# LayerNorm rows moved from VectorE to ScalarE and GpSimd, small gate products to GpSimd, gate logits issued earlier

## The chip, the cores and the metric

One core of one Trainium2 chip runs the whole kernel in one launch. The metric is device time in microseconds (us), the median of three runs.

## What is computed

The input is 16 colour images of 256x256 floats. Each image becomes one sequence of 256 tokens (its rows) with 256 features (its columns):

```
h = edge(x)                                  # grey, two 3x3 Scharr filters, abs, sum / 2
h = h + mixer(layernorm(h))                  # Mamba-like: in-projection, gates, rotated B and C,
                                             # decay-weighted scores over 256 tokens, 8 heads, out-projection
h = h + ffn(layernorm(h))                    # shared FFN + top-2 of 8 experts, hidden 1024, gates from xn @ gate_w.T
layernorm(v) = (v - mean(v)) / sqrt(var(v) + 1e-5)
```

In the mixer each token has, per head, dt = softplus, tr = sigmoid(trap) = 0.5 tanh(trap/2) + 0.5, alpha = exp(A dt), gamma = tr dt, beta = (1 - tr) dt alpha.

## The kernel before

There are three blocks: a short setup, the mixer over the 16 images (to about 577 us), and the expert block (routing, shared FFN, experts). The change touches the mixer block only.

In the mixer the five engines each run a list of named pieces, one list entry per engine that has a part in it. The order is written out by hand in `ORDER` (L362), and it is the same for all engines: each engine walks `ORDER` in every step, and runs the pieces that it owns, in order, with semaphore waits between engines. One step carries four images at once: stage A pieces (grey, edge filter, first LayerNorm) work on the image two ahead, stage B pieces (projections, gates, rotation) on the next, stage C pieces (scores, outputs of the heads) on the current one, stage D pieces (out-projection result, second LayerNorm, gate logits) on the one before. Steps -2 to 2 and 13 to 16 are written out, the middle ones run in a loop of two steps per pass. So 14 steps or so carry the full load.

The heads go in four pairs j = 0 to 3. For pair j, `k{j}` on TensorE spreads the decay row (L985) and makes the scores (L993, L995), on ScalarE makes the decays (L559, L560), and on GpSimd masks them with an affine select (L629). `f{j}` on VectorE adds the unrotated scores in PSUM (L788), `m{j}` multiplies scores by masked decay (L798), and `y{j}` on TensorE makes the outputs from that (L966 to L968). `y1` and `y3` on VectorE finish half of the heads' output (L809, L811).

The pieces that the change touches:

- `t2` (VectorE, L823) makes `hout`, the image's h after the mixer. `ln2` takes its mean and variance (L654, L658). `n2` on GpSimd makes rstd with an add and a power (L589, L591, 128x2 each). `n2` on VectorE subtracts the mean and multiplies by rstd, 128x256 twice (L664, which the first LayerNorm uses as well), to `xn`.
- `t3`: TensorE transposes `xn` (L1040), ScalarE copies the result to `xnT` (L573), SyncE stores `hout` and `xn`.
- `lg`: TensorE makes the gate logits with eight f32 matmuls of 8 columns (L1048) into PSUM bank R1, and VectorE copies them out (L837). `th` on TensorE (L953 to L956, the cumulated rotation angles) writes the same bank, so it waits for that copy.
- `pb` on VectorE: the angles' rows (L723), the decay in two halves (L729, L731), then `tr`, `gam`, `omb`, `bet` (L733, L736, L738, L742, 128x16 each). `pb` on GpSimd copies the decay's halves (L638). `xg` and `xb` on GpSimd use gam and bet (L604, L611).
- `t1` on TensorE transposes the gated output (L1017), behind `y3` on VectorE.

The lines that order the logits before the change:

```python
ORDER = [..., "t3", "y2", "k3", "f3", "m3", "pc", "z0", "cg", "lg", "w", "y3", "xg", "xb", "xi", "th", "t1", ...]
```

Of the kernel before, what the change touches and what calls it, by code (L numbers as in the profile page):

```python
# [24 lines left out]
ACT = mybir.ActivationFunctionType  # L25
ALU = mybir.AluOpType
# [98 lines left out]
def kept_memory(a, m):  # L125

    small = lambda n: a.take(2 * n, F32).rearrange("p (m n) -> p m n", m=2)
    m["wg"] = a.take(KC * NE, F32).rearrange("p (k e) -> p k e", k=KC)
    m["halfs"] = a.take(2, F32)
    m["ximg"] = a.take(6 * W, F32).rearrange("p (c m w) -> p c m w", c=3, m=2)  # L130
    m["xt"] = [m["ximg"][:, r] for r in range(2)]
    m["hout"] = a.take(2 * W, F32).rearrange("p (m w) -> p m w", m=2)
    m["xn"] = a.take(2 * W, F32).rearrange("p (m w) -> p m w", m=2)
    m["xnT"] = a.take(2 * W, F32).rearrange("p (k t) -> p k t", k=KC)
    m["stat2"], m["mv2"], m["rs2"] = small(6), small(2), small(1)


def mixer_memory(a, m):
# [162 lines left out]
def mixer_block(nc, m, x, w_ffn):  # L301
    with ExitStack() as ctx:
        sem = lambda n: ctx.enter_context(nc.semaphore(n))
# [7 lines left out]
        s_hout, s_xnout = sem("h_stored"), sem("xn_stored")  # L311
# [11 lines left out]
        s_tr, s_gam, s_omb, s_bet = sem("trap"), sem("gamma"), sem("one_minus"), sem("beta")  # L323
# [13 lines left out]
        s_h, s_h0 = sem("h_done"), sem("residual_kept")  # L337
        s_st2, s_mv2, s_eps2, s_rs2, s_xn = (sem(n) for n in (
            "ln2_stats", "ln2_mean_var", "ln2_eps", "ln2_rstd", "xn_done"))
        s_nt, s_ntc, s_lg, s_lgc = sem("xnT_psum"), sem("xnT_sbuf"), sem("logits_psum"), sem("logits_sbuf")  # L340
        s_on = sem("waits_parted")
        s_w1, s_w2 = sem("ffn_hi_done"), sem("ffn_lo_done")

        def alone(eng):


            eng.sem_inc(s_on, 1)

        def wait(eng, s, v):

            if not isinstance(v, int) or v > 0:
                eng.wait_ge(s, v)
# [6 lines left out]

        ORDER = ["k0", "m0", "t2", "turn", "dx", "ln2", "uT", "h0", "f1", "n2", "y0", "k1", "grey", "m1", "pa", "wv", "greyv", "sp",  # L362
                 "y1", "split", "k2", "f2", "m2", "pb", "px", "halo", "t3", "y2", "k3", "f3", "m3", "pc", "z0", "cg", "lg", "w",
                 "y3", "xg", "xb", "xi", "th", "t1", "sin", "conv", "z1", "bt", "ln1", "f0", "u"]
        STAGE = {n: "A" for n in ("grey", "greyv", "split", "halo", "conv", "ln1", "u")}
        STAGE.update({n: "C" for n in ("k0", "k1", "k2", "k3", "f1", "f2", "f3", "m0", "m1", "m2", "m3", "y0", "y1", "y2", "y3",
                                       "w", "t1", "dx")})
        STAGE.update({n: "D" for n in ("t2", "ln2", "n2", "t3", "lg", "wv")})

        def program(eng, pieces):  # L370


            def step(s, p):
                for name in ORDER:
                    if name not in pieces:
                        continue
                    ahead = {"A": 2, "B": 1, "C": 0, "D": -1}[STAGE.get(name, "B")]
                    if isinstance(s, int) and not 0 <= s + ahead < NIMG:
                        continue
                    if name in ("ln2", "n2", "t3", "lg") and isinstance(s, int) and s == NIMG:  # L380
                        continue
                    if name in ("grey", "greyv", "split", "halo") and isinstance(s, int) and s == -2:
                        continue
                    pieces[name](s + ahead, (p + ahead) % 2)

            for s in range(-2, 3):
                step(s, s % 2)
            with eng.Fori(1, NIMG // 2 - 2) as j:
# [62 lines left out]
        def _(act):  # L451
# [112 lines left out]
            def t1(b, p):  # L564
                for mt in range(2):
                    act.wait_ge(s_ot, 2 * b + mt + 1)
                    A(m["ogT"][0][:, mt], (YB, CB)[mt][:, :].rearrange("p (c t) -> p c t", c=4), ACT.Copy,
                      scale=S_GATED).then_inc(s_oh, 1)

            def t3(b, p):  # L570
                act.wait_ge(s_nt, b + 1)
                wait(act, s_lg, b)
                A(m["xnT"], R1[:, :].rearrange("p (k t) -> p k t", k=KC), ACT.Copy).then_inc(s_ntc, 1)  # L573

            act.wait_ge(m["s_wi"], 64)
            for hi, w32 in m["hi_parts"]:
                A(hi, w32, ACT.Copy, scale=S_W).then_inc(m["s_hi"], 1)
            program(act, dict(grey=grey, split=split, conv=conv, h0=h0, uT=uT, w=w, pa=pa, pb=pb, pc=pc, px=px, cg=cg, z0=z(0),
                              z1=z(1), th=th, sin=sin, t1=t1, t3=t3,
                              **{f"k{j}": pair(j) for j in range(4)}))  # L580

        @block.gpsimd
        def _(pool):
            g = nc.gpsimd

            def rstd(mv, rs, eps, s_in, s_mid, s_out, b):
                pool.wait_ge(s_in, b + 1)
# [45 lines left out]
            def pb(b, p):  # L633

                pool.wait_ge(s_pl, b + 1)
                alone(pool)
                t = m["pc4"][p]
                g.tensor_copy(t[:, :, LO_AT:LO_ROWS], t[:, :, 0:NH]).then_inc(s_pcd, 1)  # L638

            def n2(b, p):  # L640
                rstd(m["mv2"], m["rs2"], EPS, s_mv2, s_eps2, s_rs2, b)

            program(pool, dict(pb=pb, ln1=ln1, xg=xg, xb=xb, dx=dx, n2=n2, **{f"k{j}": pair(j) for j in range(4)}))

        @block.vector
        def _(dve):
# [72 lines left out]
            def pb(b, p):  # L719
                dt = m["sp"][:, :, 0:NH]  # L720
                nw(s_ta, b)

                TT(m["qf"].rearrange("p (m h r) -> p m h r", m=2, h=NH),  # L723
                   m["tan"].rearrange("p m (o r) -> p m o r", o=1).to_broadcast([P, 2, NH, R]),
                   dt.rearrange("p m (h o) -> p m h o", o=1).to_broadcast([P, 2, NH, R]), ALU.mult).then_inc(s_q, 1)
                nw(s_pd, b)
                wait(dve, s_row, b - 1)
                hi, lo = (t[:, :, 0:NH] for t in m["pc"][p])
                TS(hi, m["pd"], S_Q, None, ALU.mult).then_inc(s_ph, 1)  # L729
                nw(s_ph, b)  # L730
                STT(lo, m["pd"], S_Q, hi, ALU.mult, ALU.subtract).then_inc(s_pl, 1)  # L731
                nw(s_tt, b)
                TS(m["tr"], m["ttr"], 0.5, 0.5, ALU.mult, ALU.add).then_inc(s_tr, 1)  # L733
                nw(s_tr, b)
                wait(dve, s_xg, 2 * b)
                TT(m["gam"], m["tr"], dt, ALU.mult).then_inc(s_gam, 1)  # L736
                nw(s_gam, b)
                TT(m["omb"], dt, m["gam"], ALU.subtract).then_inc(s_omb, 1)  # L738
                nw(s_omb, b)
                nw(s_al, b)  # L740
                wait(dve, s_xb, 2 * b)
                TT(m["bet"], m["omb"], m["dec1"], ALU.mult).then_inc(s_bet, 1)  # L742

            def pc(b, p):
                nw(s_qh, b)
# [73 lines left out]
            def t2(b, p):  # L819
                dve.wait_ge(s_op, b + 1)  # L820
                nw(s_h0, b)
                wait(dve, s_hout, 16 * b)
                STT(m["hout"], R3[:, :].rearrange("p (m w) -> p m w", m=2), 1.0 / (S_OG * S_W), m["h0"][p],  # L823
                    ALU.mult, ALU.add).then_inc(s_h, 1)

            def ln2(b, p):
                dve.wait_ge(s_h, b + 1)
                moments(m["hout"], m["stat2"], m["mv2"], s_st2, s_mv2, b)

            def n2(b, p):  # L830
                wait(dve, s_xnout, 16 * b)
                wait(dve, s_nt, b)
                normed(m["hout"], m["xn"], m["mv2"], m["rs2"], s_rs2, s_xn, b)

            def lg(b, p):
                dve.wait_ge(s_lg, b + 1)
# [3 lines left out]
            for n, (lo, w32, hi) in enumerate(m["low_parts"]):  # L840
                dve.wait_ge(m["s_hi"], n + 1)
                STT(lo, w32, S_W, hi, ALU.mult, ALU.subtract).then_inc(s_lo, 1)
            program(dve, dict(greyv=grey, split=split, ln1=ln1, u=u, uT=uT, wv=w, pa=pa, sp=sp, pb=pb, pc=pc, cg=cg, th=th, bt=bt, xi=xi, t1=t1, t2=t2, ln2=ln2, n2=n2, lg=lg, y1=lambda b, p: half(b, p, 0),
                              y3=lambda b, p: half(b, p, 1), **{f"f{j}": full(j) for j in range(4)},
                              **{f"m{j}": masked(j) for j in range(4)}))

# [845 lines left out]
```

## Time and profile before

| | |
|---|---|
| median of 3 runs | 1204.02 us (1199.0 to 1208.4) |
| the profiled execution's own time | 1203.07 us |
| its span in the profile | 1201.1 us |
| mean granted TensorE clock | 0.973 |
| TensorE busy | 1130.2 us, 94% |
| VectorE busy | 764.4 us, 64% |
| ScalarE busy | 693.7 us, 58% |
| GpSimd busy | 477.4 us, 40% |

The span is what the profiler saw from the first to the last instruction, 2 us less than the execution's own time. Busy shares are means over the mixer and the expert block, which have different limits. A busy TensorE is not one at its peak, since matmuls overlap and their ends are modelled. The granted clock is 1.0 at 2.4 GHz and 0.5 at 1.2 GHz.

### The profile page before, as it was taken

How to read it: one execution, taken by the hardware profiler on the slowest of the kernel's cores; microseconds unless marked ns; L12 is line 12 of the kernel's file. 1: busy time of each engine (PE TensorE's matmuls, PEld its weight loads, DVE VectorE, ACT ScalarE, POOL GpSimd, SP SyncE). 2: the span in 40 equal slices, each digit the busy share in tenths (PEclk: the TensorE clock that was granted, in tenths of full speed). 3: DMA queues.
4: the chain of work that ended last, by engine and by line, in shares of the span. 5: the costliest groups of instructions: out<-in, count | busy, mean ns of one | idle time of the engine just before them, and what ended most of it. 6: DMA issues, size and time to landing. Idle time of an engine off the chain costs nothing.

```text
span 1201.1 us, 29008 instructions
## 1 busy us (share of the span) xinstructions
PE 1130.2 (94%) x9822; PEld 970.6 (81%) x9823; DVE 764.4 (64%) x1458; ACT 693.7 (58%) x1305; POOL 477.4 (40%) x531
## 2 busy tenths in 40 slices
PE   2799999999999999997889999999999999999998
PEld 1577787777787777776679898899989998999897
DVE  5699999999988899995486543344334333433342
ACT  2677677677666667763457745445544554455443
POOL 0233344433334333442047751445444544454421
PEclk9899999999999999996789999999999999999999
DMA  5112222122222222211235521233223322332225
GB/s 197 45 45 80 80 81 66 54 74 79 61 78 62 79 79 79 72 53 36 98 104 198 199 82 51 40 51 51 44 45 52 52 44 45 52 52 43 53 45 176
DMA packets 61969, 89.42 MB, mean 74 GB/s; under 512 B 8736, under 2 KB 52304, under 8 KB 61856
## 3 DMA queue, kind: packets, MB, share of 16 engines
q1 hardware_dynamic: 44254, 66.08, 17.3%
q0 software_dynamic: 17072, 20.61, 10.6%
q10 hardware_dynamic: 594, 2.09, 0.5%
q8 instruction: 29, 0.48, 0.2%
q14 instruction: 20, 0.16, 0.0%
HBM read 56.86 MB, written 26.88 MB: 70 GB/s over the span
## 4 chain that ended last, share of the span: by engine, by line
PE 49%; DVE 2%; ACT 1%; issue 0%; DVEq 0%
PE bank L296 16%; PE bank L298 16%; PE bank L297 16%; PE bank L1530 2%; ACT scratch L1377 0%; DVE scratch L1422 0%; DVE scratch L1437 0%; ACT scratch L1382 0%; DVE scratch L1429 0%; ACT L1377 0%; ACT scratch L1372 0%; DVE ffn_hi L1131 0%; DVE ffn_hi L1092 0%; DVE ffn_hi L1089 0%; DVE ffn_hi L1154 0%
## 5 line engine op out<-in xcount | busy, mean ns | idle before, releaser
L1377 ACT ACTIVATE scratch<-bank 128x512 f32<-128x512 f32 x220 | 130.8, 595 | 262.0 <-PE bank L298 244.7
L298 PE MATMUL bank<-scratch,ffn_lo 128*128 128x256 f16 x1008 | 277.8, 276 | 0.0
L1429 DVE SCALAR_TENSOR_TENSOR scratch<-scratch 128x512 f16<-128x512 f32 x220 | 152.4, 695 | 173.8 <-ACT scratch L1382 173.8
L296 PE MATMUL bank<-scratch,ffn_hi 128*128 128x256 f16 x880 | 241.7, 275 | 4.4 <-DVE scratch L1422 4.3
L296 PE MATMUL bank<-ffn_hi,scratch 128*128 (+1 forms) x880 | 241.1, 274 | 4.5 <-DVE scratch L1437 4.5
L297 PE MATMUL bank<-scratch,ffn_hi 128*128 128x256 f16 x880 | 241.7, 275 | 0.0
L297 PE MATMUL bank<-ffn_lo,scratch 128*128 (+1 forms) x880 | 241.1, 274 | 0.0
L298 PE MATMUL bank<-ffn_hi,scratch 128*128 (+1 forms) x880 | 241.1, 274 | 0.0
L1338 POOL DMA_INDIRECT h_sum<-scratch x78 | 125.6, 1610 | 207.0 <-DVE scratch L1444 195.2
L296 PE MATMUL bank<-scratch 128*128 128x256 f16 (+3 forms) x512 | 143.5, 294 | 25.8 <-PEq L187 16.7
L298 PE MATMUL bank<-scratch 128*128 128x256 f16 (+3 forms) x512 | 144.6, 293 | 0.0
L297 PE MATMUL bank<-scratch 128*128 128x256 f16 (+3 forms) x512 | 144.5, 293 | 0.0
L1382 ACT ACTIVATE scratch<-scratch 128x512 f16<-128x512 f32 x220 | 138.6, 630 | 8.9
L1444 DVE TENSOR_SCALAR scratch<-bank,scratch 128x256 f32<-128x256 f32 x78 | 34.2, 480 | 128.3 <-PE bank L298 128.3
L298 PEld LDWEIGHTS bank<-scratch,ffn_lo 128*128 (+1 forms) x1008 | 99.8, 99 | 12.6
L1331 POOL DMA_INDIRECT scratch<-x_rows,scratch x78 | 78.9, 1012 | 54.5 <-issue 22.6
L296 PEld LDWEIGHTS bank<-scratch,ffn_hi 128*128 (+1 forms) x880 | 86.7, 99 | 16.0 <-DVE scratch L1422 3.3
L296 PEld LDWEIGHTS bank<-ffn_hi,scratch 128*128 128x128 f16 x880 | 86.5, 98 | 14.7 <-issue 5.0
L297 PEld LDWEIGHTS bank<-scratch,ffn_hi 128*128 (+1 forms) x880 | 86.7, 99 | 10.5
L298 PEld LDWEIGHTS bank<-ffn_hi,scratch 128*128 128x128 f16 x880 | 86.6, 98 | 10.4
L297 PEld LDWEIGHTS bank<-ffn_lo,scratch 128*128 128x128 f16 x880 | 86.5, 98 | 10.3
L1350 POOL DMA_INDIRECT slot_table<-scratch x64 | 70.5, 1102 | 52.8 <-DVE scratch L1160 33.6
(216 smaller groups left out, 2377.7 us busy)
## 6 DMA issues: line engine op xcount, KB each, us to landing
scratch<-in_x SPq DMA_DIRECT2D x16, 768.0 KB, 5.4
scratch<-in_w_ffn SPq DMA_DIRECT2D x16, 640.0 KB, 5.0
ffn_lo<-in_w_ffn SPq DMA_DIRECT2D x16, 512.0 KB, 3.6
h_sum<-scratch SPq DMA_DIRECT2D x29, 256.0 KB, 4.1
ffn_hi<-ffn_hi SPq DMA_DIRECT2D x16, 448.0 KB, 3.4
x_rows<-scratch SPq DMA_DIRECT2D x16, 256.0 KB, 5.4
scratch<-x_rows SPq DMA_DIRECT2D x16, 256.0 KB
scratch<-h_sum SPq DMA_DIRECT2D x16, 256.0 KB, 2.8
```

Source lines behind the costliest of these rows:

```text
L296: pe.matmul(out, a[0], b[0], start=start, stop=False, skip_group_check=True)
L297: pe.matmul(out, a[0], b[1], start=False, stop=False, skip_group_check=True)
L298: return pe.matmul(out, a[1], b[0], start=False, stop=stop, skip_group_check=True)
L1331: pool.indirect_dma_start(xt[i % 2][:, h, :], None, m["xd"], col(ids, 2 * (i - S1) + h)).then_inc(s_xg[i % 2], 16)
L1338: pool.indirect_dma_start(m["h_dram"], col(ids, 2 * (i - S1) + h), ysb[i % 2][:, h, :], None, compute_op=ALU.add).then_inc(s_add, 16)
L1350: pool.indirect_dma_start(m["sd"], col(m["slots"][k], t), m["pairs"][:, t, k, :], None).then_inc(s_pairs, 16)
L1377: A(hs[n % 2], H[n][:, :], ACT.Silu, scale=inv1).then_inc(s_silu, 1)
L1382: A(hT[r][0][:, 2 * n:2 * n + 2, :], hs[n % 2].rearrange("p (c t) -> p c t", c=2), ACT.Copy, scale=S_FH).then_inc(s_hh, 1)
L1429: STT(hT[r][1][:, c, :], hs[n % 2].rearrange("p (c t) -> p c t", c=2), S_FH, hT[r][0][:, c, :], ALU.mult, ALU.subtract).then_inc(s_hl, 1)
L1444: last = v_.tensor_scalar(ysb[r][:, h, :], Y[:, h * W:(h + 1) * W], gate[:, bass.ds(2 * i - (2 * S1 - h), 1)], None, ALU.mult)
L1530: last = nc.tensor.transpose(TX[:, k * T + mt * P:k * T + (mt + 1) * P], xt[r][:, mt, k * P:(k + 1) * P], m["ident"])
```

## The change

1. The second LayerNorm's rows. VectorE's `n2` goes. GpSimd's `n2` makes, behind rstd, `nb2 = -mean * rstd` with two more operations of 128x2. A new piece `nx` on ScalarE writes `xn = hout * rs2 + nb2`, two activations of 128x256 with scale and bias from memory. It stands behind `grey` in the order. `t2` on VectorE now also waits until the previous image's `xn` is made.
2. `tr`, `gam`, `omb` and `bet` move from VectorE's `pb` to GpSimd's `pb`, behind its copy, each waiting for the one before.
3. `lg` on TensorE moves from behind `cg` to right behind `k3`. VectorE's copy of the logits becomes a piece of its own, `lgc`, behind `m3` and ahead of `pc`.

```diff
-        ORDER = [..., "f1", "n2", "y0", "k1", "grey", "m1", "pa", ...,
+        ORDER = [..., "f1", "n2", "y0", "k1", "grey", "nx", "m1", "pa", ...,
-                 ..., "t3", "y2", "k3", "f3", "m3", "pc", "z0", "cg", "lg", "w",
+                 ..., "t3", "y2", "k3", "lg", "f3", "m3", "lgc", "pc", "z0", "cg", "w",
...
+            def nx(b, p):                                  # ScalarE
+                act.wait_ge(s_nb2, b + 1)
+                wait(act, s_xnout, 16 * b)
+                wait(act, s_nt, b)
+                for mt in range(2):
+                    A(m["xn"][:, mt, :], m["hout"][:, mt, :], ACT.Identity, scale=m["rs2"][:, mt, :],
+                      bias=m["nb2"][:, mt, :]).then_inc(s_xn, 1)
...
                 g.tensor_copy(t[:, :, LO_AT:LO_ROWS], t[:, :, 0:NH]).then_inc(s_pcd, 1)      # GpSimd, pb
+                dt = m["sp"][:, :, 0:NH]
+                pool.wait_ge(s_sp, b + 1)
+                alone(pool)
+                pool.wait_ge(s_tt, b + 1)
+                alone(pool)
+                g.tensor_scalar(m["tr"], m["ttr"], 0.5, 0.5, ALU.mult, ALU.add).then_inc(s_tr, 1)
+                pool.wait_ge(s_tr, b + 1)
+                g.tensor_tensor(m["gam"], m["tr"], dt, ALU.mult).then_inc(s_gam, 1)
+                pool.wait_ge(s_gam, b + 1)
+                g.tensor_tensor(m["omb"], dt, m["gam"], ALU.subtract).then_inc(s_omb, 1)
+                pool.wait_ge(s_omb, b + 1)
+                alone(pool)
+                pool.wait_ge(s_al, b + 1)
+                g.tensor_tensor(m["bet"], m["omb"], m["dec1"], ALU.mult).then_inc(s_bet, 1)
...
             def n2(b, p):                                  # GpSimd
                 rstd(m["mv2"], m["rs2"], EPS, s_mv2, s_eps2, s_rs2, b)
+                g.tensor_scalar(m["nb2"], m["mv2"][:, :, 0:1], -1.0, None, ALU.mult).then_inc(s_nm2, 1)
+                pool.wait_ge(s_nm2, b + 1)
+                alone(pool)
+                pool.wait_ge(s_rs2, b + 1)
+                g.tensor_tensor(m["nb2"], m["nb2"], m["rs2"], ALU.mult).then_inc(s_nb2, 1)
...
-                nw(s_tt, b)                                # VectorE, pb
-                TS(m["tr"], m["ttr"], 0.5, 0.5, ALU.mult, ALU.add).then_inc(s_tr, 1)
-                nw(s_tr, b)
-                wait(dve, s_xg, 2 * b)
-                TT(m["gam"], m["tr"], dt, ALU.mult).then_inc(s_gam, 1)
-                nw(s_gam, b)
-                TT(m["omb"], dt, m["gam"], ALU.subtract).then_inc(s_omb, 1)
-                nw(s_omb, b)
-                nw(s_al, b)
-                wait(dve, s_xb, 2 * b)
-                TT(m["bet"], m["omb"], m["dec1"], ALU.mult).then_inc(s_bet, 1)
...
                 wait(dve, s_hout, 16 * b)                  # VectorE, t2
+                wait(dve, s_xn, 2 * b)
...
-            def n2(b, p):                                  # VectorE
-                wait(dve, s_xnout, 16 * b)
-                wait(dve, s_nt, b)
-                normed(m["hout"], m["xn"], m["mv2"], m["rs2"], s_rs2, s_xn, b)
```

`alone(eng)` only adds 1 to a semaphore that nobody waits for, to part two waits.

## Rows read from the trace of the kernel before

**Rows 1.** The page: busy us, share of the span and instructions by engine.
```profile
PE 1130.2 (94%) x9822; PEld 970.6 (81%) x9823; DVE 764.4 (64%) x1458; ACT 693.7 (58%) x1305; POOL 477.4 (40%) x531
```

**Rows 2.** Timeline, VectorE: start us, us, line, operation; first, seventh, twelfth of L823.
```profile
89.01 0.68 DVE L823 SCALAR_TENSOR_TENSOR scratch<-bank,scratch 128x512 f32<-128x512 f32 x1
...
282.81 0.68 DVE L823 SCALAR_TENSOR_TENSOR scratch<-bank,scratch 128x512 f32<-128x512 f32 x1
...
452.84 0.68 DVE L823 SCALAR_TENSOR_TENSOR scratch<-bank,scratch 128x512 f32<-128x512 f32 x1
```

**Rows 3.** Windows: PE, PEld, DVE, ACT, POOL busy; granted clock; DMA. One stretch, then five.
```profile
270.10:273.50 3.40, 3.40 (x37) 3.16 (x36) 3.37 (x5) 1.52 (x4) 0.86 (x1) 1.00 0.45 116
302.30:305.70 3.40, 3.29 (x20) 2.57 (x21) 2.77 (x3) 0.08 (x1) 1.12 (x2) 0.50 0.51 121
...
438.90:442.20 3.30, 3.30 (x21) 2.81 (x19) 2.12 (x3) 0.66 (x2) 0.43 (x1) 0.50 0.62 165
```

**Rows 4.** Timeline, TensorE, the step before 282.81, at full clock; idle before in brackets.
```profile
262.14 0.43 PE L966 MATMUL bank<-ffn_hi,ffn_lo 128*128 128x64 f32 x2 [0.57 <-DVE ffn_lo L798]
...
267.22 1.06 PE L1048 MATMUL bank<-scratch 128*128 128x8 f32 x8
...
269.94 0.27 PE L953 MATMUL bank<-scratch 128*128 128x256 f16 x1 [0.27 <-DVE scratch L837]
...
271.69 1.04 PE L1017 MATMUL bank<-scratch,ffn_lo 128*128 128x128 f32 x8
```

**Rows 5.** Timeline, TensorE, the next step (VectorE L823 at 282.81).
```profile
302.41 0.37 PE L953 MATMUL bank<-scratch 128*128 128x256 f16 x1 [0.27 <-DVE scratch L837]
...
305.76 1.04 PE L1017 MATMUL bank<-scratch,ffn_lo 128*128 128x128 f32 x8
```

**Rows 6.** Timeline, VectorE, the same step as rows 4.
```profile
253.82 0.82 DVE L664 TENSOR_SCALAR scratch<-scratch 128x256 f32<-128x256 f32 x2
254.56 0.54 DVE L798 TENSOR_TENSOR ffn_lo<-bank,ffn_hi 128x384 f32<-128x384 f32 x1
...
263.98 0.17 DVE L742 TENSOR_TENSOR ffn_lo<-ffn_lo,ffn_hi 128x16 f32<-128x16 f32 x1
264.70 1.03 DVE L788 TENSOR_TENSOR bank<-bank,scratch 128x384 f32<-128x384 f32 x2 [0.55 <-PE bank L995]
265.64 0.55 DVE L798 TENSOR_TENSOR ffn_lo<-bank,ffn_hi 128x384 f32<-128x384 f32 x1
...
270.55 0.95 DVE L811 TENSOR_TENSOR ffn_lo<-ffn_lo,ffn_hi 128x512 f32<-128x512 f32 x1
```

**Rows 7.** Timeline, GpSimd, the same step.
```profile
252.91 0.71 POOL L591 TENSOR_TENSOR scratch<-scratch 128x2 f32<-128x2 f32 x1
253.58 0.41 POOL L629 TENSOR_SCALAR_AFFINE_SELECT ffn_hi<-ffn_hi 128x256 f32<-128x256 f32 x1
...
263.61 0.21 POOL L638 COPY ffn_lo<-ffn_lo 128x32 f16<-128x32 f16 x1 [2.66 <-DVE ffn_lo L731]
265.02 0.41 POOL L629 TENSOR_SCALAR_AFFINE_SELECT ffn_hi<-ffn_hi 128x256 f32<-128x256 f32 x1 [1.20 <-ACT ffn_hi L560]
```

**Rows 8.** Groups by line and shape, GpSimd, whole span: count, busy us, mean ns.
```profile
L620 POOL TENSOR_TENSOR ffn_hi<-ffn_hi,scratch 128x512 f32<-128x512 f32 x32 | 32.7, 1042 | 0.0
...
L591 POOL TENSOR_TENSOR scratch<-scratch 128x2 f32<-128x2 f32 x31 | 22.2, 715 | 2.6
```

**Rows 9.** Timeline, ScalarE, the same step.
```profile
255.78 0.23 ACT L490 ACTIVATE scratch<-scratch 128x32 f32<-128x32 f32 x1 [1.65 <-DVE scratch L706]
...
262.84 0.60 ACT L573 ACTIVATE scratch<-bank 128x512 f32<-128x512 f32 x1
```

**Rows 10.** Groups by line and shape, ScalarE, 88 to 545 us.
```profile
L559 ACT ACTIVATE ffn_lo<-bank,ffn_lo 128x256 f32<-128x256 f32 x56 | 26.6, 474 | 0.0
...
L504 ACT ACT_TABLE_LOAD x14 | 18.0, 1283 | 0.3
...
L468 ACT ACTIVATE scratch<-bank 128x256 f32<-128x256 f32 x26 | 10.0, 383 | 21.2 <-PE bank L864 21.1
```

More of the change, by code:

```diff
@@ L134, in kept_memory @@
     m["xnT"] = a.take(2 * W, F32).rearrange("p (k t) -> p k t", k=KC)
-    m["stat2"], m["mv2"], m["rs2"] = small(6), small(2), small(1)
+    m["stat2"], m["mv2"], m["rs2"], m["nb2"] = small(6), small(2), small(1), small(1)
 def mixer_memory(a, m):
@@ L339, in mixer_block @@
             "ln2_stats", "ln2_mean_var", "ln2_eps", "ln2_rstd", "xn_done"))
+        s_nm2, s_nb2 = sem("ln2_minus_mean"), sem("ln2_bias")
         s_nt, s_ntc, s_lg, s_lgc = sem("xnT_psum"), sem("xnT_sbuf"), sem("logits_psum"), sem("logits_sbuf")
@@ L352, in wait @@
                 eng.wait_ge(s, v)
-        ORDER = ["k0", "m0", "t2", "turn", "dx", "ln2", "uT", "h0", "f1", "n2", "y0", "k1", "grey", "m1", "pa", "wv", "greyv", "sp",
-                 "y1", "split", "k2", "f2", "m2", "pb", "px", "halo", "t3", "y2", "k3", "f3", "m3", "pc", "z0", "cg", "lg", "w",
+        ORDER = ["k0", "m0", "t2", "turn", "dx", "ln2", "uT", "h0", "f1", "n2", "y0", "k1", "grey", "nx", "m1", "pa", "wv", "greyv", "sp",
+                 "y1", "split", "k2", "f2", "m2", "pb", "px", "halo", "t3", "y2", "k3", "lg", "f3", "m3", "lgc", "pc", "z0", "cg", "w",
                  "y3", "xg", "xb", "xi", "th", "t1", "sin", "conv", "z1", "bt", "ln1", "f0", "u"]
@@ L367, in mixer_block @@
                                        "w", "t1", "dx")})
-        STAGE.update({n: "D" for n in ("t2", "ln2", "n2", "t3", "lg", "wv")})
+        STAGE.update({n: "D" for n in ("t2", "ln2", "n2", "nx", "t3", "lg", "lgc", "wv")})
         def program(eng, pieces):
@@ L379, in step @@
                         continue
-                    if name in ("ln2", "n2", "t3", "lg") and isinstance(s, int) and s == NIMG:
+                    if name in ("ln2", "n2", "nx", "t3", "lg", "lgc") and isinstance(s, int) and s == NIMG:
                         continue
@@ L578, in _ @@
             program(act, dict(grey=grey, split=split, conv=conv, h0=h0, uT=uT, w=w, pa=pa, pb=pb, pc=pc, px=px, cg=cg, z0=z(0),
-                              z1=z(1), th=th, sin=sin, t1=t1, t3=t3,
+                              z1=z(1), th=th, sin=sin, t1=t1, t3=t3, nx=nx,
                               **{f"k{j}": pair(j) for j in range(4)}))
@@ L842, in _ @@
                 STT(lo, w32, S_W, hi, ALU.mult, ALU.subtract).then_inc(s_lo, 1)
-            program(dve, dict(greyv=grey, split=split, ln1=ln1, u=u, uT=uT, wv=w, pa=pa, sp=sp, pb=pb, pc=pc, cg=cg, th=th, bt=bt, xi=xi, t1=t1, t2=t2, ln2=ln2, n2=n2, lg=lg, y1=lambda b, p: half(b, p, 0),
+            program(dve, dict(greyv=grey, split=split, ln1=ln1, u=u, uT=uT, wv=w, pa=pa, sp=sp, pb=pb, pc=pc, cg=cg, th=th, bt=bt, xi=xi, t1=t1, t2=t2, ln2=ln2, lgc=lg, y1=lambda b, p: half(b, p, 0),
                               y3=lambda b, p: half(b, p, 1), **{f"f{j}": full(j) for j in range(4)},
```

## The prediction

> **What bounds the kernel now.** I read the page first. TensorE is busy 94% of the span and VectorE 64% [rows 1], but the change lies in the mixer block alone, so the shares of the whole say little. What matters is the time of one step there. I took the start of VectorE's L823, which runs once a step. The first seven starts lie 193.80 us apart, so 32.30 us a step; the next five steps take 170.03 us, 34.01 us each [rows 2]. The same instructions run in both, so something other than the work costs 1.71 us a step in five steps.
>
> The windows say what. In each of those five steps the granted clock is 0.50, the 1.2 GHz level, for some 3.4 us, from just before `th`; three of the windows are not shown and read the same. In the same place of the step before them it is 1.00, 2.4 GHz [rows 3]. The timeline of TensorE shows the price at the spot: from the first matmul of `th` to the first transpose of `t1` it takes 269.94 to 271.69, 1.75 us, at full clock, and 302.41 to 305.76, 3.35 us, at half clock, 1.60 us more [rows 4, 5]. What did the engine do before the clock fell? It ran `cg` (small matmuls), then the eight logit matmuls with 8 columns each, 1.06 us in which the array has next to nothing to stream, then the small ones of `y3`, and then it sat idle 0.27 us, released by VectorE's copy of the logits, L837 [rows 4, 5]. That is the thinnest stretch of the step, and the only place where the clock falls in the full steps. It falls in some steps and not in others with the same work, so this stretch is near the edge.
>
> Next, the waits at full clock. I follow the step of rows 4 backwards from `th`: L837 on VectorE stands behind `pc` and `cg`, and those behind `m3` at 265.64 and `f3` at 264.70. `f3` waited 0.55 us for TensorE's scores of `k3` [rows 6], these come behind `y2`, and `y2` waited 0.57 us for `m2` on VectorE [rows 4]. `m2` stands behind an unbroken run on VectorE that begins ahead of `m1` at 254.56 [rows 6]. So the step goes over VectorE from `m1` to `m2`, over TensorE for `y2` and `k3`, over VectorE from `f3` to `y3`, and over TensorE's `t1` and what follows. Neither engine alone is the bound; both are nearly full, and a saving counts only inside its own part of this chain.
>
> **Part 1, the LayerNorm rows.** VectorE loses 0.82 us (L664, 253.82) right ahead of `m1` [rows 6], inside the chain. But `m1` also needs GpSimd's mask of pair 1, and that stands behind `n2` on GpSimd: L591 from 252.91, the mask from 253.58 to 253.99 [rows 7]. It was ready 0.57 us before `m1` began. Now two more small operations are queued ahead of it. An operation of this size that does not take a power lasts about 0.21 us (the copy L638), and 0.1 us is the semaphore between two that depend on each other; I take 0.3 us for the first and 0.25 us for the second, 0.55 us in all. The first mask ends at 254.54, `m1` begins at about 254.65 with 0.1 us for the hand-over, against 254.56 before. So the 0.82 us are given to a wait of the same length: **+0.1 us a step, taken as 0**. No row shows a multiply of 128x2 on GpSimd. Its bounds are 0.21 us (L638) [rows 7] and 0.715 us (L591, a power) [rows 8]; I take 0.25 us, since a multiply of 128x512, 256 times as wide, costs only 1.04 us (L620) [rows 8], so the 0.715 us must be the power.
>
> ScalarE gains two activations. With immediates 256 columns cost 0.383 us (L468), with one operand from memory 0.474 us (L559) [rows 10]; with two I take 0.56 us, 1.1 us for both. They start at about 254.25, once `nb2` is there, and end at about 255.4. ScalarE idles there for 1.65 us, from 254.13 until L490 at 255.78 [rows 9]. So they are covered with 0.4 us to spare; behind them are queued ScalarE's `pa` and through it VectorE's `sp`. Their first reader, `t3` on TensorE, stands just ahead of `y2` at 262.14 [rows 4], SyncE's two stores later still: cost 0. VectorE's new wait in `t2` is for an event 30 us old: cost 0.
>
> **Part 2, the four gate products.** VectorE loses 4 operations that end at 264.15 (L742) and then waits 0.55 us for `k3`'s scores [rows 6]. `f3` cannot begin earlier than TensorE allows, so the saving becomes a longer wait: 0. GpSimd has the room: its copy L638 ends at 263.82 and the next mask begins at 265.02 after 1.20 us of idle time [rows 7]. Four dependent operations of 0.21 to 0.25 us with 0.1 us between them take about 1.35 us, so the mask starts some 0.15 us late, ends at 265.6 and `m3`, at 265.64 before, begins at most 0.1 us late: 0 to +0.1 us a step. Their readers on GpSimd (`xg`, `xb`) stand behind that mask anyway.
>
> A rule speaks against parts 1 and 2. The trace has GpSimd at 1.04 us for 512 columns with two inputs [rows 8]. The Trainium skill (GPSIMD Engine Reference, Engine selection) sends elementwise work to VectorE and has GpSimd about 2 times slower with two inputs. By that factor on VectorE's 0.17 us (L742) [rows 6] each of the four two-input products (one in `n2`, three in `pb`) would be 0.35 us instead of 0.25 us, 0.4 us a step, and the sum below some 5.6 us higher, near 1200 us.
>
> **Part 3, the logits.** The eight matmuls keep their 1.06 us on TensorE; they move from between `cg` and `y3` to between `k3` and `z0`. `z0` and `cg` come 1.06 us later, `y3` at the same time. `cg` now ends where the logits ended, at 268.28 [rows 4]; ScalarE copies its results for VectorE's part ahead of `y3`, and I bound that delay by 0 and 0.2 us and take 0. VectorE's copy is made before `pc`, so L809 and L811 stay where they are; the copy only changes place. The logits now need `xnT` earlier: ScalarE's copy L573 ends at 263.44 [rows 9], and `k3` on TensorE ends just before `f3` at 264.70 [rows 6], so nothing waits for it. `th` loses its wait: 0.27 us of idle time [rows 4]. What is late next? `t1` needs `y3` of VectorE, L811, which ends at 271.50 [rows 6], and `t1` began at 271.69 [rows 4]. So at full clock at most 0.1 to 0.2 us of the gain are left, and they pay for the 0.1 us of parts 1 and 2.
>
> What it does for the clock is the larger thing. The thinnest stretch is broken up: the logit matmuls are 3 us away from `th`, full 512-column matmuls of `z0` lie between, and the wait ahead of `th` is gone. The new neighbourhood of the logit matmuls is the 0.57 us wait, `y2`, `k3`, then they: also thin, but longer and with dense 256-column matmuls in between. I expect the falls of the clock in the full steps to go.
>
> **The sum.** At full clock 14 steps x (0.1 + 0.1 - 0.15) is under 1 us: 0. The clock: 5 x 1.71 = 8.5 us less. From the profiled execution's own time, 1203.07 us, that is 1194.5 us. The median of three before is 1204.02 us, so it had about as many falls, and the lowest, 1199.0 us, would be an execution with two to three; with none it makes 1194 to 1195.5. I take **1195 us**. The tail of the mixer (from 545 us) keeps its order and its half clock: 0. The time moves by 0.7%, and 1% is about what a measurement of this kernel can tell from no change.
>
> **The rivals.**
> (a) The clock falls elsewhere. For it: the wait ahead of `y2` stays and the logit matmuls now follow close behind. Then the five falls stay, only at `z0`: 1203 us, and 1211 us with ten falls. Against it: between the wait and the logits lies more dense work than `cg` and `y3` had.
> (b) VectorE's relief counts. It sheds 0.82 + 4 x 0.2 = 1.6 us of a 32.3 us step. If the mask is earlier than I think, `m1` to `m2` moves up and the 0.57 us ahead of `y2` [rows 4] go: 14 x 0.57 = 8 us more, 1187 us. For it: VectorE is nearly full. Against: the mask's time above.
> (c) Slower: GpSimd's small two-input operations cost what L591 costs, 0.715 us. Then the mask of pair 1 starts 0.46 us later still, and the chain of `pb` takes 3 x 0.46 = 1.4 us more, both on the step's chain through `m1` and `m3`: 14 x (0.1 + 0.46 + 0.1 + 1.4) = 29 us, 1195 + 29 = 1224 us. It decides from a price p at which 4(p - 0.25) + 0.2 eats the 8.5 us: 0.61 us a step, p = 0.35 us; slower by 1% needs 20.5 us, p = 0.57 us. Against it is the 1.04 us for 512 columns.
> (d) The change does not do what it says: the Identity activation makes ScalarE load a table ahead of `nx` and another behind it, 1.28 us each (L504 [rows 10]), of which 0.4 us fit the rest of its idle time. Of the other 2.2 us I let 0.5 us a step reach VectorE through `sp`: 1195 + 7 = 1202 us; if all do, 1226 us. Against it: the plain copies and scalings here cause no load of their own.
>
> **How the numbers follow.** Forecast (clock falls gone, the rest even) 0.53, with its own range 1190 to 1200. (a) 0.14, (b) 0.19, (c) 0.06, (d) 0.03, the rest 0.05 spread. The range takes in (b) below with a little more, since the sum of two small savings per step could reach 0.9 us (12 us), and (a) above: 1183 to 1207. Faster by over 1% means under 1192.0 us: all of (b) and a quarter of the forecast, 0.34. Slower by over 1% is over 1216 us: (c), 0.06. The rest, 0.60, is within 1%.
>
> **What would show it.** Right: no window of 0.50 around `th` between 90 and 540 us, L823 every 32.2 to 32.4 us in all full steps, `th` right behind `y3` with no wait on L837, a new wait of 0.2 to 0.4 us on TensorE ahead of `t1`; VectorE idle about 0.7 us ahead of `m1` and 1.3 us ahead of `f3`; `y2` still waiting 0.5 us and more for `m2`. Wrong: small GpSimd operations above 0.35 us, windows of 0.50 at `z0`, a table load ahead of `nx`, or a step below 32 us.

## The result, and the profile after

The changed kernel takes 1201.25 us (median of 20 runs, 1195.47 to 1202.17), the kernel before 1203.81 us (20 runs, 1195.88 to 1208.40). The ratio is 0.9971, with a 95% interval of 0.9959 to 0.9983: 0.3% faster, where I had said 0.7%. The profiled executions differ by the same amount: a span of 1198.3 us against 1201.1 us, 2.8 us less.

The page of the changed kernel, busy us, share and instructions by engine, answers to [rows 1]:

```profile
PE 1127.1 (94%) x9822; PEld 967.3 (81%) x9823; DVE 741.2 (62%) x1364; ACT 711.8 (59%) x1335; POOL 496.0 (41%) x625
```

VectorE is busy 23 us less, ScalarE and GpSimd 18 and 19 us more. Of the 23 us hardly anything arrives at the end.

VectorE's line that runs once a step is L841 now. Timeline of the changed kernel, first, seventh, fourteenth and last start, for [rows 2]:

```profile
91.90 0.68 DVE L841 SCALAR_TENSOR_TENSOR scratch<-bank,scratch 128x512 f32<-128x512 f32 x1
...
286.56 0.68 DVE L841 SCALAR_TENSOR_TENSOR scratch<-bank,scratch 128x512 f32<-128x512 f32 x1
...
513.48 0.68 DVE L841 SCALAR_TENSOR_TENSOR scratch<-bank,scratch 128x512 f32<-128x512 f32 x1
...
573.68 0.69 DVE L841 SCALAR_TENSOR_TENSOR scratch<-bank,scratch 128x512 f32<-128x512 f32 x1 [3.83 <-PE bank L298]
```

And the same line of the kernel before, fourteenth and last start, which the prediction does not use:

```profile
517.63 0.68 DVE L823 SCALAR_TENSOR_TENSOR scratch<-bank,scratch 128x512 f32<-128x512 f32 x1
...
576.50 0.69 DVE L823 SCALAR_TENSOR_TENSOR scratch<-bank,scratch 128x512 f32<-128x512 f32 x1 [3.69 <-PE bank L298]
```

These split the 2.8 us. The thirteen steps from the first to the fourteenth start take 421.6 us against 428.6 us: 7.0 us gained. The first start comes at 91.90 us against 89.01 us: 2.9 us lost. The last two steps take 60.2 us against 58.9 us: 1.3 us lost. Behind that, both need 624.6 us.

The windows say where the clock was low. Columns as in [rows 3]: PE, PEld, DVE, ACT, POOL busy, granted clock, DMA share, GB/s. Changed kernel, two stretches of the first steps, one from the logits through `th` in a full step, one of the last steps:

```profile
47.50:50.50 3.00, 3.00 (x17) 2.06 (x15) 1.93 (x2) 1.36 (x3) 0.00 (x0) 0.51 0.58 206
57.50:64.00 6.50, 6.38 (x41) 5.53 (x40) 2.94 (x7) 2.99 (x7) 3.03 (x5) 0.50 0.01 3
300.90:307.70 6.80, 6.80 (x61) 5.61 (x60) 6.47 (x11) 5.34 (x10) 6.03 (x8) 1.00 0.23 66
538.50:545.00 6.50, 5.50 (x28) 4.24 (x29) 2.75 (x5) 1.55 (x5) 2.83 (x4) 0.50 0.00 1
```

The full steps run at 1.00 throughout, also those that are not shown. The falls there (a fall is a stretch in which the granted clock is 0.50) are gone, as forecast. But the clock is at 0.50 twice in the first steps, for some 10 us, where the kernel before has none between 40 and 300 us, and once more at 538 us, for 6.8 us, where the kernel before has 3.4 us (at 544 us). The kernel before, both places:

```profile
40.00:300.00 260.00, 244.58 (x2119) 200.31 (x2117) 238.79 (x489) 185.06 (x391) 100.92 (x153) 1.00 0.23 70
544.70:548.10 3.40, 3.40 (x18) 2.42 (x18) 1.95 (x4) 0.78 (x3) 2.82 (x4) 0.50 0.00 0
```

TensorE in a full step and, first row, in the first steps, for [rows 4, 5] (idle before in brackets):

```profile
46.31 0.27 PE L296 MATMUL bank<-scratch 128*128 128x256 f16 x1 [3.54 <-issue]
...
298.48 0.43 PE L979 MATMUL bank<-ffn_hi,ffn_lo 128*128 128x64 f32 x2 [0.83 <-DVE ffn_lo L815]
...
300.94 1.06 PE L1061 MATMUL bank<-scratch 128*128 128x8 f32 x8
...
305.85 0.27 PE L966 MATMUL bank<-scratch 128*128 128x256 f16 x1
...
307.91 1.09 PE L1030 MATMUL bank<-scratch,ffn_lo 128*128 128x128 f32 x8
```

`th` (L966) follows `y3` without a wait. `y2` (L979) waits 0.83 us for `m2`, no less than before. TensorE is idle 3.54 us in one piece ahead of the edge filter of image 1 (46.31). In the kernel before the same idle time is cut in two, 1.24 us ahead of `th`, then `th`, then 2.33 us:

```profile
43.72 0.28 PE L953 MATMUL bank<-scratch 128*128 128x256 f16 x1 [1.24 <-DVE ffn_hi L748]
...
47.98 0.27 PE L296 MATMUL bank<-scratch 128*128 128x256 f16 x1 [2.33 <-issue]
```

VectorE, ScalarE and GpSimd in the same full step, for [rows 6], [rows 9] and [rows 7]:

```profile
290.81 0.56 DVE L815 TENSOR_TENSOR ffn_lo<-bank,ffn_hi 128x384 f32<-128x384 f32 x1 [0.81 <-POOL ffn_hi L638]
...
297.88 0.54 DVE L815 TENSOR_TENSOR ffn_lo<-bank,ffn_hi 128x384 f32<-128x384 f32 x1
...
301.05 1.03 DVE L805 TENSOR_TENSOR bank<-bank,scratch 128x384 f32<-128x384 f32 x2 [1.27 <-PE bank L1008]
...
306.78 1.08 DVE L828 TENSOR_TENSOR ffn_lo<-ffn_lo,ffn_hi 128x512 f32<-128x512 f32 x1
```

```profile
290.55 1.10 ACT L576 ACTIVATE scratch<-scratch 128x256 f32<-128x256 f32 x2 [0.46 <-POOL scratch L669]
292.05 0.23 ACT L491 ACTIVATE scratch<-scratch 128x32 f32<-128x32 f32 x1 [0.40 <-DVE scratch L734]
```

```profile
288.96 0.71 POOL L600 TENSOR_TENSOR scratch<-scratch 128x2 f32<-128x2 f32 x1
289.76 0.25 POOL L665 TENSOR_SCALAR scratch<-scratch 128x2 f32<-128x2 f32 x1
290.19 0.19 POOL L669 TENSOR_TENSOR scratch<-scratch 128x2 f32<-128x2 f32 x1 [0.18 <-POOL scratch L665]
290.37 0.41 POOL L638 TENSOR_SCALAR_AFFINE_SELECT ffn_hi<-ffn_hi 128x256 f32<-128x256 f32 x1
...
299.95 0.21 POOL L647 COPY ffn_lo<-ffn_lo 128x32 f16<-128x32 f16 x1 [2.65 <-DVE ffn_lo L759]
300.21 0.20 POOL L653 TENSOR_SCALAR ffn_hi<-ffn_hi 128x16 f32<-128x16 f32 x1
300.50 0.22 POOL L655 TENSOR_TENSOR ffn_lo<-ffn_hi,scratch 128x16 f32<-128x16 f32 x1
300.80 0.22 POOL L657 TENSOR_TENSOR ffn_lo<-scratch,ffn_lo 128x16 f32<-128x16 f32 x1
301.29 0.22 POOL L661 TENSOR_TENSOR ffn_lo<-ffn_lo,ffn_hi 128x16 f32<-128x16 f32 x1 [0.28 <-POOL ffn_lo L657]
301.48 0.41 POOL L638 TENSOR_SCALAR_AFFINE_SELECT ffn_hi<-ffn_hi 128x256 f32<-128x256 f32 x1
```

VectorE's `m1` (290.81) waited 0.81 us for the mask, the length of the LayerNorm rows that it no longer does. `f3` (301.05) waited 1.27 us for TensorE. `y3` (L828) ends at 307.86, just ahead of `t1` on TensorE (307.91). On ScalarE the two activations of `nx` take 1.10 us, and 0.40 us of idle time are left behind them. On GpSimd the mask starts 1.41 us after the power (288.96 to 290.37), where it was 0.67 us.

### The profile page after: what moved, and what is told of

The parts are those of the page before. It is cut to its first block, busy times and chain, and to the rows that moved or that the text cites. A ratio compares the mean times of both kernels' runs of the same rounds, so it can differ in the third digit from the quotient of the medians.

```text
span 1198.3 us, 29095 instructions
## 1 busy us (share of the span) xinstructions
PE 1127.1 (94%) x9822; PEld 967.3 (81%) x9823; DVE 741.2 (62%) x1364; ACT 711.8 (59%) x1335; POOL 496.0 (41%) x625
## 3 DMA queue, kind: packets, MB, share of 16 engines
HBM read 56.86 MB, written 26.88 MB: 70 GB/s over the span
## 4 chain that ended last, share of the span: by engine, by line
PE 49%; DVE 2%; ACT 1%; issue 0%; DVEq 0%
PE bank L296 16%; PE bank L297 16%; PE bank L298 16%; PE bank L1543 2%; ACT scratch L1390 0%; DVE scratch L1435 0%; DVE scratch L1450 0%; ACT scratch L1395 0%; DVE scratch L1442 0%; ACT L1390 0%; ACT scratch L1385 0%; DVE ffn_hi L1144 0%; DVE ffn_hi L1102 0%; DVE ffn_hi L1105 0%; DVE ffn_hi L1101 0%
## 5 line engine op out<-in xcount | busy, mean ns | idle before, releaser
L1457 DVE TENSOR_SCALAR scratch<-bank,scratch 128x256 f32<-128x256 f32 x78 | 34.1, 478 | 128.0 <-PE bank L298 128.0
```

Of the source, the lines that this page charges most:

```text
L1457: last = v_.tensor_scalar(ysb[r][:, h, :], Y[:, h * W:(h + 1) * W], gate[:, bass.ds(2 * i - (2 * S1 - h), 1)], None, ALU.mult)
```

## The experiments

Each kernel has one profile, so "full step", falls and first start are those of one execution, while the median is over 4 to 20. Each comparison is with the kernel before in the same session: its median is 1204.34 us beside the first four, 1203.80 us beside the next four, 1203.99 us beside the last four. "Full step" is the mean of the thirteen steps between the first and the fourteenth start of the VectorE line that makes h.

| kernel | median us | ratio, 95% interval | full step | falls in full steps | first start |
|---|---|---|---|---|---|
| before (profile) | 1203.81 | | 32.97 | 5 | 89.01 |
| changed (profile) | 1201.25 | 0.9971 (0.9959 to 0.9983) | 32.43 | 0 | 91.90 |
| part 3 alone | 1196.43 | 0.9940 (0.9917 to 0.9963) | 32.26 | 0 | 90.21 |
| part 1 alone | 1215.40 | 1.0096 (1.0062 to 1.0129) | 33.64 | 9 | 93.38 |
| part 2 alone | 1197.31 | 0.9955 (0.9929 to 0.9981) | 32.48 | 1 | 92.20 |
| parts 1 and 2 | 1217.72 | 1.0115 (1.0075 to 1.0156) | 33.91 | 11 | 93.31 |
| changed kernel again | 1201.29 | 0.9975 (0.9959 to 0.9992) | 32.43 | 0 | 93.31 |
| masks first | 1181.80 | 0.9825 (0.9808 to 0.9842) | 31.57 | 0 | 93.14 |
| first steps filled | 1194.68 | 0.9924 (0.9911 to 0.9938) | 32.41 | 0 | 88.03 |
| parts 2 and 3 | 1196.67 | 0.9935 (0.9921 to 0.9948) | 32.25 | 0 | 91.96 |
| parts 1 and 2, copy earlier | 1200.51 | 0.9965 (0.9947 to 0.9984) | 32.43 | 0 | 88.88 |
| masks first, gates back | 1184.12 | 0.9844 (0.9811 to 0.9876) | 31.52 | 0 | 90.12 |
| masks first, first steps filled | 1181.57 | 0.9827 (0.9789 to 0.9865) | 31.56 | 0 | 88.30 |
| the same, last step filled | 1178.25 | 0.9792 (0.9766 to 0.9818) | 31.57 | 0 | 87.96 |

**Part 3 alone.**

```diff
-  "k3", "f3", "m3", "pc", "z0", "cg", "lg", "w"
+  "k3", "lg", "f3", "m3", "lgc", "pc", "z0", "cg", "w"
```

> Only part 3: the logit matmuls behind the scores of pair 3, their copy behind m3; LayerNorm rows and gate products stay on VectorE. Theory A (the thin stretch of logits, y3 and the wait ahead of th makes the clock fall): no window at 0.50 in the full steps, th without its wait on the copy, 32.3 us a step as the kernel before has at full clock, and a time of 1196 to 1201 us, depending on falls in the first steps. Theory B (the falls went because VectorE was relieved or because the step got another length): falls stay, some steps at 34 us, 1203 us.

1196.43 us. Its timeline, first and fourteenth start:

```profile
90.21 0.68 DVE L823 SCALAR_TENSOR_TENSOR scratch<-bank,scratch 128x512 f32<-128x512 f32 x1
...
509.56 0.68 DVE L823 SCALAR_TENSOR_TENSOR scratch<-bank,scratch 128x512 f32<-128x512 f32 x1
```

No fall in the full steps, 32.26 us each. Theory A holds for part 3: by itself it does what the whole change does there, and it is faster than the whole change by nearly 5 us. (The window of 3.4 us at 0.50 that it has in the first steps, at 59 us, is one fall where the changed kernel has two.)

**Part 1 alone.** The diff of part 1 as in the change, the other two parts left out.

> Only part 1: LayerNorm rows on ScalarE, -mean*rstd on GpSimd; gate products on VectorE, logits in their old place. Theory A: falls of the clock ahead of th as before (some steps at 34 us), steps at full clock 32.3 to 32.45 us, with VectorE idle 0.5 to 0.8 us ahead of m1 for the mask: 1203 to 1206 us. Theory B: no falls in the full steps, 1196 to 1201 us.

1215.40 us, slower than I expected from either theory: the falls are as before in kind, but they come in nine steps in a row. TensorE's `th` in the first of them, with its wait, then the windows of the first and the ninth:

```profile
243.07 0.27 PE L963 MATMUL bank<-scratch 128*128 128x256 f16 x1 [0.28 <-DVE scratch L847]
```

```profile
243.20:246.30 3.10, 3.10 (x21) 2.42 (x20) 2.54 (x3) 0.00 (x0) 0.89 (x1) 0.52 0.34 96
516.80:519.80 3.00, 3.00 (x19) 2.44 (x18) 2.02 (x2) 0.23 (x1) 0.33 (x1) 0.50 0.92 308
```

So part 1 alone costs 1%, most of it through the clock: a step with a fall takes 34.0 to 34.2 us, and falls once begun repeat to the end of the full steps. In the kernel before they came in five steps and stopped. The four falls more make some 7 of the 12.6 us between the two spans (1213.7 against 1201.1 us). The first start, behind two falls in the first steps, is 4.4 us later (93.38 us).

**Part 2 alone.** The diff of part 2 as in the change.

> Only part 2: the four gate products on GpSimd. Theory A: falls ahead of th as before, steps at full clock 32.3 to 32.4 us, VectorE idle 1.3 us ahead of f3: 1203 to 1205 us. Theory B (VectorE's relief takes the falls away): no falls in the full steps, 1196 to 1201 us.

1197.31 us, which is theory B's time. But its profile has both the wait ahead of `th` and one fall in the full steps (34.50 us, the third step), and its other full steps take 32.2 to 32.5 us as before. So VectorE's relief is worth nothing at full clock; what part 2 changed is how often the clock falls, in the twelve executions as well (1195.3 to 1201.3 us). The trace shows that it falls once and does not repeat, not why. That stays open.

**Parts 1 and 2.** The changed kernel with this line of its order undone:

```diff
-  "k3", "lg", "f3", "m3", "lgc", "pc", "z0", "cg", "w"
+  "k3", "f3", "m3", "pc", "z0", "cg", "lg", "lgc", "w"
```

> Parts 1 and 2 with the logits in their old place. Theory A: the falls ahead of th are back in a third to a half of the full steps, so 1203 to 1207 us, slower than the changed kernel. Theory B: as the changed kernel, 1196 to 1201 us, all full steps at 32.4 us.

1217.72 us with eleven falls. Theory A's direction, and more than its size. Against the changed kernel, part 3 is worth 16 us here.

**Parts 1 and 2, with only the copy earlier.** It separates the two halves of the thin stretch.

```diff
-  "pc", "z0", "cg", "lg", "lgc", "w"
+  "pc", "z0", "lgc", "cg", "lg", "w"
```

> Parts 1 and 2 with the logit matmuls in their old place ahead of y3, but VectorE's copy of them ahead of its part of cg instead of behind it, so that th waits for it no longer (or less). It tells apart the two halves of the thin stretch. If the wait of 0.3 us is needed for the fall: no falls in the full steps, 1196 to 1202 us. If the eight thin matmuls are enough by themselves: falls in most full steps, 34 us each, 1210 to 1218 us.

1200.51 us, no fall in the full steps. TensorE's logits and `th`, then VectorE's first start, its copy, its fourteenth start:

```profile
300.56 1.06 PE L1061 MATMUL bank<-scratch 128*128 128x8 f32 x8
...
302.84 0.27 PE L966 MATMUL bank<-scratch 128*128 128x256 f16 x1
...
88.88 0.68 DVE L841 SCALAR_TENSOR_TENSOR scratch<-bank,scratch 128x512 f32<-128x512 f32 x1
...
302.32 0.16 DVE L850 COPY scratch<-bank 128x16 f32 x1
...
510.47 0.68 DVE L841 SCALAR_TENSOR_TENSOR scratch<-bank,scratch 128x512 f32<-128x512 f32 x1
```

The logits are still ahead of `y3`. The copy starts at 302.32 and `th` (302.84) follows `y3` without a wait. 0.3 us of idle time, eleven falls or none: the wait is needed for the fall, the thin matmuls alone do not make it. The converse was not run: no kernel keeps the wait and moves the thin matmuls away. The nearest row is `y2`'s wait in the changed kernel, 0.83 us (298.48) and thus longer, with no fall behind it. This profile's execution took 1195.20 us and has no window at 0.50 between 40 and 530 us. With the same full steps as the changed kernel (32.43 us) it is 5 to 7 us shorter than the changed kernel's two profiled executions, 3.0 and 4.4 us of that by its first start.

**The changed kernel again.**

> The changed kernel as it is, for more draws: its 20 times lie in two groups, about 1196 us at a mean clock of 0.980 and about 1201 us at 0.974. Theory: the groups differ by falls of the clock in the first steps (at 47 and 57 us in its profile), not by the full steps. Then a draw of the lower group shows full steps of 32.4 us as in the other, and fewer windows at 0.50 before 70 us. Rival: the groups differ in the full steps.

Six of seven times are 1200.9 to 1202.3 us at a clock of 0.974, one is 1195.49 us at 0.980. The profiled one is of the upper group (1201.81 us): falls from 49 and 59 us, full steps as in the first draw. No profile shows the lower group itself, so the theory is not settled here; the copy-earlier kernel's profile, without falls in the first steps, is the nearest to it.

**First steps filled.**

```diff
 def conv(b, p):                      # TensorE
+    if isinstance(b, int) and b == 1:
+        fill(14)                     # 14 matmuls 128x512 f16 into bank YB, which nobody reads yet
 ...
 def turn(b, p):
+    if isinstance(b, int) and b == 1:
+        fill(8)
```

> The changed kernel with 14 and 8 matmuls that nobody reads in TensorE's two long waits of the first steps, ahead of the edge filter of image 1 and the transposes of image 1. Theory A (TensorE's idle 3.5 us ahead of that filter makes the clock fall, and that is where the upper group of the changed kernel loses its 5 us): no windows at 0.50 between 40 and 70 us, first L841 near 88.5 us instead of 91.9, all times near 1196 us. Rival (the groups have another cause): two groups as before, 1196 and 1201 us.

1194.68 us, all five times 1193.2 to 1196.1 us. First and fourteenth start:

```profile
88.03 0.68 DVE L841 SCALAR_TENSOR_TENSOR scratch<-bank,scratch 128x512 f32<-128x512 f32 x1
...
509.38 0.68 DVE L841 SCALAR_TENSOR_TENSOR scratch<-bank,scratch 128x512 f32<-128x512 f32 x1
```

The falls of the first steps are gone, the first start comes 3.9 us earlier, the full steps stay at 32.41 us, and there is one group of times. So of the 6.0 us between the spans of the two profiled executions (1198.3 and 1192.3 us) most are lost in the first steps. Another 1.2 us come from the last two steps, where nothing was filled: the fall at 538 us is 3.4 us long again instead of 6.8 us. Why is open.

**Parts 2 and 3 without part 1.**

> Parts 2 and 3 without part 1: LayerNorm rows stay on VectorE. Theory A (part 1 only lengthens the step by 0.1 us and is worth nothing): full steps 32.25 us and no falls in them, 1194 to 1199 us, below the changed kernel. Rival (part 1 carries part of the gain): 1199 to 1203 us.

1196.67 us. The step is 32.25 us against 32.43 us with part 1 and 32.26 us with part 3 alone. So at full clock part 1 costs 0.18 us a step, part 2 nothing.

**Masks first.** GpSimd's two operations become a piece `nb` of their own, behind `k1`'s masks, and `nx` on ScalarE, which waits for them, moves behind `m1` and `pa`.

```diff
-  "k1", "grey", "nx", "m1", "pa"
+  "k1", "nb", "grey", "m1", "pa", "nx"
```

> The changed kernel with GpSimd's two operations for -mean*rstd behind the masks of pair 1, and nx behind pa on ScalarE. Theory A (VectorE's saving went into the wait for the mask): m1 starts 0.5 us earlier, the wait ahead of y2 shrinks from 0.8 us to 0.3 us, a full step goes from 32.43 to 31.9 us, and the time falls by 6 to 8 us, to 1189 to 1195 us. Rival (the step is bound elsewhere, VectorE's saving is worth nothing): 32.4 us a step, 1196 to 1201 us.

1181.80 us (1181.47 to 1188.00; the profiled execution is the slowest of the five, with two falls in the first steps). That is 7 us below my range. VectorE's first start, `m1`, and fourteenth start, then TensorE's `t3` and `y2`:

```profile
93.14 0.68 DVE L843 SCALAR_TENSOR_TENSOR scratch<-bank,scratch 128x512 f32<-128x512 f32 x1
...
286.13 0.56 DVE L817 TENSOR_TENSOR ffn_lo<-bank,ffn_hi 128x384 f32<-128x384 f32 x1
...
503.58 0.68 DVE L843 SCALAR_TENSOR_TENSOR scratch<-bank,scratch 128x512 f32<-128x512 f32 x1
```

```profile
293.11 0.60 PE L1055 MATMUL bank<-scratch 128*128 128x128 f32 x4
293.80 0.43 PE L981 MATMUL bank<-ffn_hi,ffn_lo 128*128 128x64 f32 x2
```

`m1` and `y2` wait for nothing, and the step is 31.57 us, 0.86 us less than with the masks behind. VectorE's saving was real and went into the wait for the mask. The edit also moves `nx`, and no run has the one without the other; but in the changed kernel ScalarE is idle 0.40 us between `nx` and `pa`, so `nx` held nothing up there.

**Masks first, gate products back on VectorE.**

> The version with the masks first, but the gate products back on VectorE (parts 1 and 3 only). Theory: their four operations on VectorE lie in front of the wait for the scores of pair 3, so the full step stays at 31.5 us; in the first steps th starts later and TensorE's idle time is split, so the fall at 47 us may go. 1179 to 1186 us. Rival (part 2 carries a gain in the full steps): 32 us a step, 1188 us or more.

1184.12 us, 31.52 us a step. In the full steps part 2 carries nothing. Its profile has only the second of the two falls of the first steps.

**Masks first, first steps filled.**

> The version with the masks first, and the two fills of the first steps. Both gains add: full steps 31.55 us, first L843 near 88 us, one group of times, 1178 to 1182 us.

1181.57 us (1179.49 to 1185.83, four runs). The first start is at 88.30 us, but the medians do not separate from the version without the fills, of which three of five runs were in the lower group. Inconclusive in time, clear in the profile. The times do not form one group, so my expectation missed there.

**The last step filled too.**

```diff
 def k(b, p):                         # TensorE, pair 0 of image 15
+    if last_one(b) and j == 0:
+        pe.wait_ge(s_sz, 2 * NIMG)
+        tail(14)                     # matmuls into bank R2, free by then; 8, 5, 4 ahead of y1 to y3, 6 and 2 x 3 ahead of t1, t2
```

> The same, and matmuls that nobody reads in TensorE's waits of the last step too, ahead of its pieces for the last image. Theory (the last step runs 20 us at half clock because TensorE's own waits thin it out): the windows at 0.50 between 540 and 562 us go or shrink, the last steps get 3 to 7 us shorter, 1173 to 1178 us. Rival (the last step is a chain over the other engines, or the fills delay it as much as they help): 1178 to 1183 us.

1178.25 us (1177.79 to 1178.41). The last two starts and a window without the fill of the last step, then with it (the windows have the columns of [rows 3]):

```profile
528.38 0.69 DVE L843 SCALAR_TENSOR_TENSOR scratch<-bank,scratch 128x512 f32<-128x512 f32 x1 [0.78 <-PE bank L298]
...
555.26 0.69 DVE L843 SCALAR_TENSOR_TENSOR scratch<-bank,scratch 128x512 f32<-128x512 f32 x1 [3.11 <-PE bank L298]
...
533.00:550.60 17.60, 15.47 (x73) 14.01 (x72) 7.72 (x14) 5.83 (x13) 1.63 (x4) 0.50 0.21 60
```

```profile
529.29 0.69 DVE L843 SCALAR_TENSOR_TENSOR scratch<-bank,scratch 128x512 f32<-128x512 f32 x1 [0.78 <-PE bank L298]
...
550.61 0.69 DVE L843 SCALAR_TENSOR_TENSOR scratch<-bank,scratch 128x512 f32<-128x512 f32 x1 [2.94 <-PE bank L298]
...
533.00:550.60 17.60, 16.67 (x123) 12.20 (x121) 9.84 (x18) 6.33 (x14) 2.18 (x7) 1.00 0.20 61
```

The last step goes from 26.88 us to 21.32 us, the step before it gets 1.1 us longer (30.89 against 29.81 us), and behind it 2.2 us are lost (a span of 1176.6 us less 550.61 against 1179.1 less 555.26: 626.0 against 623.8 us). Both sides of my expectation are half right: the last steps get 4.5 us shorter, but with what is lost behind them the median lies at the border of the two ranges. This is the fastest of the versions: ratio 0.9792 to the kernel before, 2.1% faster.

## Why the prediction was wrong

The forecast was 1195 us, 0.7% faster. 1201.25 us lies in its range (1183 to 1207) and on its side, but the gain is a third of the one forecast. Step by step:

**The falls ahead of `th` go.** Right. Five falls became none, and the copy-earlier kernel shows that without the 0.3 us wait there is no fall. I had argued with the thin stretch as a whole; that the thin matmuls have a part in it is not shown. The price of 1.71 us each held: with parts 1 and 2 a step with a fall takes 34.1 to 34.3 us, in the copy-earlier kernel, without falls, 32.35 to 32.54 us. 7.0 us were gained over thirteen steps, which is 5 x 1.71 us less the 1.5 us by which the full-clock step grew. Rival (a), that the clock falls at `z0`, did not happen.

**The sum, its line "from 545 us ... 0", and no line at all for the first steps.** This is the step that failed. The prediction took the clock outside the full steps to stay as it was in the kernel before, and never asked what it would do in the first steps, where TensorE waits for several us at a time. They cost 2.9 us in the profile, and the last two steps 1.3 us, together 4.2 of the 8.5 us; the 1.5 us above make the rest of the miss, 5.7 us. The kernel with the first steps filled has these 4.2 us back and comes to 1194.68 us. It is also by luck that this is next to the forecast's number, since its first start is 1.0 us ahead of that of the kernel before, which makes up for most of the longer full steps. Seven of the twenty executions of the changed kernel took 1195.5 to 1196.5 us too, the others 1198.6 to 1202.2 us; that the seven are those without falls in the first steps fits their mean clock (0.980 against 0.974) and the copy-earlier profile, but no profile of this kernel shows it. Part 2 alone and the whole change both put `th` straight behind `cg` in the first steps and join TensorE's idle time into one piece of some 3.5 us. In seven profiles with it joined, six have both falls of the first steps; in the four with it cut in two and no fill (before, part 3 alone, part 1 alone, masks first with gates back) the count is none, one, two and one. That fits a cause but does not prove one, since part 1 alone has both falls with the idle time cut, and the copy-earlier kernel has none with it joined.

**Part 1, "+0.1 us a step, taken as 0".** The mechanism was right: VectorE waits 0.81 us ahead of `m1`. The two operations delay the mask by 0.74 us, where I had 0.3 + 0.25 = 0.55 us: the first starts 0.80 us after the power, 0.13 us later than the mask did, the second 0.43 us after it, the mask 0.18 us after that. It costs 0.18 us a step, 2.3 us over thirteen; adding +0.1 us and then calling it 0 dropped a real term. Part 1 alone is 1% slower, most of it through the clock.

**Part 2, "0 to +0.1".** Right at full clock: 32.25 against 32.26 us. The products on GpSimd take 0.22 us (300.50), against my 0.25 us and 0.17 us on VectorE. The rule of the Trainium skill (GPSIMD Engine Reference, Engine selection), a factor of about 2 for two inputs, does not hold at 16 columns: the trace has a factor of 1.3. The prediction's sum by that factor, near 1200 us, is close to what was measured, but by luck: the 5.7 us are lost elsewhere.

**Part 3 at full clock.** `th` loses its wait, and `t1` waits for `y3` of VectorE instead: from the start of `th` to that of `t1` it takes 2.06 us (305.85 to 307.91) where [rows 4] have 1.75 us. That was forecast. The gain left is 0.05 us a step, 32.26 us with part 3 alone against 32.31 us (the kernel before less its five falls). The step was forecast at 32.2 to 32.4 us; in the loop every other step takes 32.5 us, in the kernel before too.

**Rival (b), 1187 us.** Its condition was an earlier mask. In the change the mask is later, so it did not come; with the masks first it did, at 1181.8 us, and larger: `m1` waits for nothing, and the step gains 0.86 us where (b) has 0.57 us. **(c)** fell with the 0.22 us. **(d)** fell: no table load stands ahead of `nx`.

What stays open: why falls in the full steps repeat nine or eleven times with part 1, five times before and once with part 2, what decides over the falls in the first steps beyond the waits there, and why the fall ahead of the last step (538 us) is 6.8 us long in both profiles of the changed kernel and 3.4 us or none in the others.

## What to carry to other kernels

Taking work off a full engine gains only what its next wait lets through: find the other inputs of the next instruction, and queue the new work on the helper engine behind what the full engine waits for. The same change was worth 0.3% with two operations ahead of the mask, and 1.7% with them behind it. And count TensorE's clock over the whole program, the first and last steps too: falls there took back 4.2 of the 8.5 us that the full steps were to gain, and part 1 alone, which lengthens a step by 0.2 us, made the kernel 1% slower.

## What the hardware showed that I had not expected

With a wait of 0.3 us behind eight 8-column matmuls and a few small ones the clock fell to 1.2 GHz in 1 to 11 of thirteen steps, at 1.7 us each; without the wait it fell in none. Once it has fallen in one step of a loop it may fall in the next ten at the same place. Forty-three matmuls that nobody reads, put in TensorE's waits of the last step, made that step 5.6 us shorter, with the clock at 2.4 instead of 1.2 GHz; 2.5 us of it are left in the span. Two dependent GpSimd operations of 0.19 to 0.25 us start 0.43 us (289.76, 290.19) and 0.49 us (300.80, 301.29) apart with two waits and a semaphore increment between them, and 0.29 to 0.30 us apart with one wait.
